# Expert-weight loads and the per-pair filler transfers issued from ScalarE's DMA queue instead of SyncE's, with the last two fillers at other places in the step order

### What is the reference?

```python
x = _layernorm(x + _attn(x, x, x, ..., causal=True), ln1_g, ln1_b)
x = _layernorm(x + _attn(x, ctx, ctx, ..., causal=False), ln2_g, ln2_b)
x = _layernorm(x + _moe(x, rw, rb, w1, b1, w2, b2), ln3_g, ln3_b)

def _moe(x, rw, rb, w1, b1, w2, b2):
    router_weights = jax.nn.softmax(xf @ rw + rb, axis=-1)
    topw, topi = jax.lax.top_k(router_weights, K)
    topw = jax.nn.softmax(topw, axis=-1)
    combine = jnp.zeros((T, E)).at[jnp.arange(T)[:, None], topi].add(topw)
    h = jax.nn.gelu(jnp.einsum('td,edf->etf', xf, w1) + b1[:, None, :], approximate=False)
    eo = jnp.einsum('etf,efd->etd', h, w2) + b2[:, None, :]
    return jnp.einsum('etd,te->td', eo, combine).reshape(x.shape)
```

### What does the change do?

The steps "fill", "first_layer" (load of `w1`) and "second_layer" (load of `w2`) leave SyncE's instruction stream and stand in ScalarE's, with the same waits, transfers and semaphores. The 16 per-pair filler transfers move; the seventeenth, which fills the spare region in `load_late`, stays on SyncE. For pairs 0 to 5 the step keeps its place in ORDER. In FINAL the filler of pair 6 moves from behind `(MOE, "slot_output", 0, 8)` to behind `(CA, "turn_context", 0, 7)`, and the filler of pair 7 from behind `(MOE, "slot_output", 0, 11)` to behind `(CA, "restore", 0, 7)`.

```diff
--- before.py
+++ after.py
@@ FINAL
-            (SA, "restore", 1, 7), (CA, "turn_context", 0, 7), (CA, "scores", 3, 6), (MOE, "second_layer", 0, 0),
+            (SA, "restore", 1, 7), (CA, "turn_context", 0, 7), (RT, "fill", 0, 6), (CA, "scores", 3, 6),
+            (MOE, "second_layer", 0, 0), ...
...
-            (MOE, "rows", 0, 7), (CA, "restore", 0, 7), (MOE, "rows", 0, 8), (MOE, "slot_output", 0, 4),
+            (MOE, "rows", 0, 7), (CA, "restore", 0, 7), (RT, "fill", 0, 7), (MOE, "rows", 0, 8),
...
-            (MOE, "slot_turn", 0, 11), (MOE, "slot_hidden", 0, 10), (MOE, "slot_output", 0, 8), (RT, "fill", 0, 6),
+            (RT, "choose", 0, 7), (MOE, "slot_turn", 0, 11), (MOE, "slot_hidden", 0, 10), (MOE, "slot_output", 0, 8),
...
-            (MOE, "slot_hidden", 0, 13), (MOE, "slot_output", 0, 11), (RT, "fill", 0, 7), (MOE, "slot_turn", 0, 15),
+            (MOE, "slot_hidden", 0, 13), (MOE, "slot_output", 0, 11), (MOE, "slot_turn", 0, 15),
@@ block.sync
-            def fill(k, p, u):
-
-                if after_pair(p):
-                    sp.wait_ge(r.s_disp, p * 64)
-                for e in (0, EXPERTS // 2):
-                    regions = dispatched.rearrange("(e p q n) w -> p q e (n w)", e=EXPERTS + 1, q=P, n=2)
-                    sp.dma_start(regions[bass.ds(p, 1), :, e:e + EXPERTS // 2].rearrange("o q e w -> (o q) e w"),
-                                 filler[:, :, :].rearrange("q (o n) w -> q o (n w)", o=1).to_broadcast([P, EXPERTS // 2, 2 * ROW])).then_inc(s_filled, 16)
...
-            def first_layer(k, n, u):
-
-                sp.wait_ge(SA.s_s1_ps, PAIRS * 8)
-                sp.dma_start(w1, moe["w1"].rearrange("e d f -> d e f")).then_inc(s_w1, 16)
-
-            def second_layer(k, n, u):
-
-                sp.wait_ge(SA.s_s2_ps, PAIRS * 8)
-                sp.dma_start(w2.rearrange("p e c d -> p (e c) d"), moe["w2"].rearrange("e (c f) d -> f (e c) d", c=FC)).then_inc(s_weights, 16)
@@ block.scalar
+            def fill(k, p, u):
+
+                if after_pair(p):
+                    act.wait_ge(r.s_disp, p * 64)
+                for e in (0, EXPERTS // 2):
+                    regions = dispatched.rearrange("(e p q n) w -> p q e (n w)", e=EXPERTS + 1, q=P, n=2)
+                    act.dma_start(regions[bass.ds(p, 1), :, e:e + EXPERTS // 2].rearrange("o q e w -> (o q) e w"),
+                                 filler[:, :, :].rearrange("q (o n) w -> q o (n w)", o=1).to_broadcast([P, EXPERTS // 2, 2 * ROW])).then_inc(s_filled, 16)
+
+            def first_layer(k, n, u):
+
+                act.wait_ge(SA.s_s1_ps, PAIRS * 8)
+                act.dma_start(w1, moe["w1"].rearrange("e d f -> d e f")).then_inc(s_w1, 16)
+
+            def second_layer(k, n, u):
+
+                act.wait_ge(SA.s_s2_ps, PAIRS * 8)
+                act.dma_start(w2.rearrange("p e c d -> p (e c) d"), moe["w2"].rearrange("e (c f) d -> f (e c) d", c=FC)).then_inc(s_weights, 16)
```

More of the change, by code:

```diff
@@ L342, in build @@
             (RT, "number", 0, 5), (CA, "shift", 0, 6), (CA, "scores", 2, 6), (MOE, "count", 0, 0),
-            (SA, "restore", 1, 7), (CA, "turn_context", 0, 7), (CA, "scores", 3, 6), (MOE, "second_layer", 0, 0),
-            (CA, "weights", 0, 6), (SA, "turn_heads", 0, 7), (SA, "mix", 3, 7), (CA, "shift", 1, 6),
-            (MOE, "table", 0, 0), (CA, "mix", 0, 6), (SA, "restore", 2, 7), (MOE, "rows", 0, 0),
+            (SA, "restore", 1, 7), (CA, "turn_context", 0, 7), (RT, "fill", 0, 6), (CA, "scores", 3, 6),
+            (MOE, "second_layer", 0, 0), (CA, "weights", 0, 6), (SA, "turn_heads", 0, 7), (SA, "mix", 3, 7),
+            (CA, "shift", 1, 6), (MOE, "table", 0, 0), (CA, "mix", 0, 6), (SA, "restore", 2, 7), (MOE, "rows", 0, 0),
             (SA, "restore", 3, 7), (SA, "norm", 0, 7), (CA, "weights", 1, 6), (CA, "weights", 2, 6),
@@ L362, in build @@
             (RT, "number", 0, 6), (MOE, "slot_turn", 0, 7), (CA, "weights", 2, 7), (CA, "mix", 1, 7),
-            (MOE, "rows", 0, 7), (CA, "restore", 0, 7), (MOE, "rows", 0, 8), (MOE, "slot_output", 0, 4),
[L364 to L370, removed]
-            (MOE, "slot_turn", 0, 11), (MOE, "slot_hidden", 0, 10), (MOE, "slot_output", 0, 8), (RT, "fill", 0, 6),
+            (MOE, "rows", 0, 7), (CA, "restore", 0, 7), (RT, "fill", 0, 7), (MOE, "rows", 0, 8),
+            (MOE, "slot_output", 0, 4), (CA, "weights", 3, 7), (CA, "mix", 2, 7), (MOE, "slot_hidden", 0, 6),
+            (CA, "restore", 1, 7), (MOE, "slot_output", 0, 5), (CA, "mix", 3, 7), (CA, "restore", 2, 7),
+            (MOE, "slot_turn", 0, 8), (MOE, "rows", 0, 9), (CA, "turn_heads", 0, 7), (MOE, "slot_output", 0, 6),
+            (MOE, "rows", 0, 10), (CA, "restore", 3, 7), (MOE, "slot_hidden", 0, 7), (MOE, "slot_turn", 0, 9),
+            (CA, "turn_heads", 1, 7), (MOE, "rows", 0, 11), (MOE, "rows", 0, 12), (CA, "norm", 0, 7),
+            (CA, "norm", 1, 7), (MOE, "rows", 0, 13), (MOE, "slot_hidden", 0, 8), (MOE, "slot_hidden", 0, 9),
+            (MOE, "slot_output", 0, 7), (MOE, "slot_turn", 0, 10), (RT, "route", 0, 7), (RT, "gate", 0, 7),
+            (RT, "choose", 0, 7), (MOE, "slot_turn", 0, 11), (MOE, "slot_hidden", 0, 10), (MOE, "slot_output", 0, 8),
             (RT, "second", 0, 7), (MOE, "slot_hidden", 0, 11), (MOE, "slot_turn", 0, 12), (MOE, "slot_output", 0, 9),
@@ L526, in rows @@
                 load(n)
-            iterations({"fill": fill, "turn": turn, "fetch": fetch, "spread_keys": spread_keys, "spread_terms": spread_terms, "first_layer": first_layer, "second_layer": second_layer, "rows": rows})
+            iterations({"turn": turn, "fetch": fetch, "spread_keys": spread_keys, "spread_terms": spread_terms, "rows": rows})
             sp.wait_ge(s_spare, 16)
@@ L897, in slot_hidden @@
                                    bias=b1[:, bass.ds(expert * FC + c, 1)]).then_inc(s_gelu, 1)
-            iterations({"route": route, "gate": gate, "second": second, "turn": turn, "turn_context": turn_context, "project": project, "project_keys": project_keys, "spread_terms": spread_terms, "shift": shift, "weights": weights, "mix": mix, "turn_heads": turn_heads, "bias_columns": bias_columns, "slot_hidden": slot_hidden})
+            iterations({"fill": fill, "first_layer": first_layer, "second_layer": second_layer, "route": route, "gate": gate, "second": second, "turn": turn, "turn_context": turn_context, "project": project, "project_keys": project_keys, "spread_terms": spread_terms, "shift": shift, "weights": weights, "mix": mix, "turn_heads": turn_heads, "bias_columns": bias_columns, "slot_hidden": slot_hidden})
             act.wait_ge(s_table, EARLY_OPS + KEPT_OPS + LATE_OPS)
```

### What does the profiler show before the change?

One profiled execution on the slowest core, in us unless ns is written; L12 is line 12 of the kernel. 1 busy time (PEld: TensorE's weight loads), 2 busy tenths in 40 slices (PEclk: granted clock), 3 DMA queues, 4 the chain that ended last, 5 costly groups with the idle time before them and its releaser, 6 DMA issues.

```text
span 460.3 us, 8815 instructions
## 1 busy us (share of the span) xinstructions
PE 376.5 (82%) x2122; PEld 254.0 (55%) x2122; DVE 313.0 (68%) x1071; ACT 292.1 (63%) x664; POOL 157.7 (34%) x196
## 2 busy tenths in 40 slices
PE   4587889999999899899999976988697678999600
PEld 2335546646546555555556543447456667999600
DVE  7335666788788688788788777656736663566446
ACT  3174598698698489569779665657956713555314
POOL 8323131232432342422522532322143153445522
PEclk9679899999999899899999998599979878999955
DMA  7612224313423432430460447612433012121053
GB/s 204 159 62 63 54 46 103 114 39 84 146 50 78 127 73 54 129 97 12 100 167 1 110 131 246 170 36 66 105 114 95 19 54 76 53 63 29 14 182 91
DMA packets 33002, 41.59 MB, mean 90 GB/s; under 512 B 4795, under 2 KB 24112, under 8 KB 32953
## 3 DMA queue, kind: packets, MB, share of 16 engines
q1 hardware_dynamic: 30680, 36.79, 30.2%
q0 software_dynamic: 2272, 4.24, 2.9%
HBM read 13.66 MB, written 14.79 MB: 62 GB/s over the span
## 4 chain that ended last, share of the span: by engine, by line
PE 58%; DVE 15%; issue 9%; ACT 6%; POOL 4%; DMA 3%; SPq 1%; DVEq 1%; another core or an unknown queue 0%; ACTq 0%; POOLq 0%
PE bank L672 11%; PE bank L767 7%; PE bank L754 7%; PE bank L659 5%; PE bank L683 5%; PE bank L640 4%; PE bank L604 3%; PE bank L639 3%; POOL dispatched L1258 3%; PE bank L605 2%; PE bank L696 2%; ACT sa_qm L837 2%; DVE ca_nm L977 2%; PE bank L647 2%; DMA sa_pt<-results 2%
## 5 line engine op out<-in xcount | busy, mean ns | idle before, releaser
L896 ACT ACTIVATE sa_us<-bank,expert_b 128x128 f32<-128x128 f32 x156 | 44.6, 369 | 39.2 <-PE bank L754 24.0
L1238 POOL TENSOR_SCALAR_AFFINE_SELECT sa_pt<-sa_pt 128x512 f32<-128x512 f32 x64 | 39.5, 642 | 68.0 <-ACT sa_pt L845 67.8
L1263 POOL DMA_INDIRECT results<-sa_us,sa_pt x39 | 40.3, 1033 | 65.2 <-DVE sa_us L1173 57.8
L977 DVE TENSOR_REDUCE sa_nm<-bank 128x4 f32<-128x512 f32 x64 | 41.7, 682 | 13.3 <-PE bank L640 12.6
L754 PE MATMUL bank<-xsT,sa_pt 128*128 128x128 f32 x312 | 46.1, 296 | 3.9 <-DVE xsT L1160 2.2
L767 PE MATMUL bank<-sa_over_qm,sa_us 128*128 x312 | 46.0, 294 | 3.4 <-ACT sa_us L896 2.3
L837 ACT CAST sa_qm<-bank 8x512 fp32r<-8x512 f32 x64 | 36.9, 576 | 16.7 <-PE bank L647 15.5
L754 PEld LDWEIGHTS bank<-xsT,sa_pt 128*128 128x128 f32 x312 | 41.5, 207 | 7.0 <-DVE xsT L1160 4.2
L767 PEld LDWEIGHTS bank<-sa_over_qm,sa_us 128*128 128x128 f32 x312 | 40.7, 204 | 5.2 <-issue 4.7
L845 ACT ACTIVATE ca_pt<-bank 77x512 f32<-77x512 f32 x64 | 34.6, 596 | 11.4 <-PE bank L659 10.8
L845 ACT ACTIVATE sa_pt<-bank 128x512 f32<-128x512 f32 x64 | 34.8, 596 | 10.1 <-PE bank L659 10.0
(11 more groups left out here) (216 smaller groups left out, 849.1 us busy)
## 6 DMA issues: line engine op xcount, KB each, us to landing
dispatched<-filler SPq DMA_DIRECT2D x17, 520.0 KB, 4.3
sa_km<-sa_ku SPq DMA_DIRECT2D x32, 128.0 KB, 2.4
sa_qm<-sa_qu SPq DMA_DIRECT2D x32, 96.0 KB
ca_qm<-ca_qu SPq DMA_DIRECT2D x32, 96.0 KB
sa_pt<-dispatched SPq DMA_DIRECT2D x39, 65.0 KB
ca_km<-ca_ku SPq DMA_DIRECT2D x32, 77.0 KB, 2.1
sa_over_km<-in_e_w SPq DMA_DIRECT2D x1, 2048.0 KB, 8.5
sa_pt<-results SPq DMA_DIRECT2D x8, 256.0 KB, 5.5
```

The costliest lines, as they stand in the source:

```text
L896: act.activation(hid[n % 2][:, c, :], bank[b][:, P * (c if n < EARLY else c % 2):][:, 0:P], ACT.Gelu, bias=b1[:, bass.ds(expert * FC + c, ...
L977: dve.tensor_reduce(k.nm[:, u, g, :], bank[home_of(p)[k, "scores", u][g % 2]][:, :].rearrange("q (j n) -> q j n", j=J)[:, :, 0:k.keys], AX ...
L1263: pool.indirect_dma_start(out=results, out_offset=bass.IndirectOffsetOnAxis(ap=xs[n % RING][:, P:P + 1].bitcast(I32), axis=0), in_=ys[n % ...
```

### How fast was the old version?

| | |
|---|---|
| median of 3 runs | 460.65 us (460.38 to 462.34) |
| profiled execution, its own time | 462.04 us |
| its span in the profile | 460.3 us, mean granted TensorE clock 0.914 |
| TensorE busy | 376.5 us, 82% |
| VectorE busy | 313.0 us, 68% |
| ScalarE busy | 292.1 us, 63% |
| GpSimd busy | 157.7 us, 34% |
| SyncE waits for scatters ahead of fillers (L458) | 29.5 us, 5 times, longest 6.1 |
| transfers from filler to `dispatched`, all from SyncE's queue | 17 of 520 KB, median 4.3 us from issue to landing |

### What did the forecast say?

The prediction took TensorE to bound the loop over pairs, busy 33.35 of 35 us. Loops 14, filler 6 in the final part 3, first filler and weight issues 1: 18 us over 460.65, so 478 us, range 467 to 488.

### What happened to the run time?

Change in run time: +8.5%.

The changed kernel takes 496.17 us, median of 10 runs (494.08 to 498.04), against 460.85 us for the kernel before in the same comparison (453.46 to 462.74, 10 runs). The ratio is 1.0848, 95% interval 1.0785 to 1.091: slower by 35 us between the medians, outside the predicted range and twice the predicted loss. All ratios here compare fast runs alone, without the runs of a kernel that lie over 1.5% above its fastest, and the kernel before has several of these; so a ratio can be higher than the quotient of the two medians. The profiled execution took 495.75 us, with a span of 494.0 us at a mean granted clock of 0.885.

What follows compares the result with a forecast made beforehand.

Steps and rivals of the forecast that it cites:

- Direction and cause: Five later loops: the filler's wait, free on SyncE, blocks ScalarE's evictions, so ScalarE resumes 4.75 us late; slower 0.90.
- The size of a loop's loss: Five later loops: TensorE loses 3.2 us, its own idle takes back part, leaving 2.8 us each, 14 us in all.
- The first victim: Loop over pairs: the output projection reading the late eviction would run at about 156.2 instead of 153.03 us.
- The idle time that takes something back: Loop over pairs: TensorE's own idle takes back part of its 3.2 us loss, leaving 2.8 us.
- The issues: At each later filler in the loops: two issues take 0.94 us after the wait, so ScalarE resumes at 155.85 us.
- The final part: After the loops: filler 6 costs 3 us, filler 7 net zero; first filler and weight issues add 1 us.
- filler 7: Final part: scatters it waits for start some 2 us earlier, the filler costs ScalarE some 2 us, net zero.
- filler 6: Final part: ScalarE resumes near 294.8 us, where it began at 291.08; 3.7 us late, of which 3 counted.
- the first filler and the weights: First filler and weight loads: their issues on ScalarE add 1 us.
- The sum: Whole kernel: 14 + 3 + 1 = 18 us over 460.65, so 478 us.
- SyncE gains nothing: In the loops: SyncE gains nothing from losing the wait, because its next spread has to wait for VectorE anyway.
- The other side, at 457 us: ScalarE's 7 us idle per loop absorbs the waits, half of GpSimd's 7.42 us returns in the final part; faster 0.05.

### Why the prediction had the right cause and half the size

The main cause of the measured 35 us is the wait for the landed scatters ahead of the fillers of pairs 1 to 5, which now stands in ScalarE's in-order stream ahead of evictions that TensorE needs. With this wait alone added to ScalarE, and all transfers left on SyncE, the kernel took 483.79 us, 1.0584 times the kernel before (458.04 us in the same comparison). With all transfers on ScalarE but the fillers of pairs 0 to 5 placed behind casts that ScalarE is still at when the scatters land, it took 466.81. The loss sits between the scatters of pair 0 and those of pair 5, five stretches with one such filler each: 203.24 us against 173.88, which is 29.4 of the 33.7 us by which the profiled span grew. (Two further kernels with unchanged loops took 171.36 and 173.72 us for the five, so a figure per loop is good to about 0.5 us.)

- **Direction and cause: right.** The prediction said that a wait that is free on SyncE would block ScalarE for 4.75 us in each of five loops. The changed kernel shows ScalarE idle 5.45 us at such a filler, of which 0.59 stood there before, so 4.9 us, and five waits of TensorE for the copy `ca_oT`, 21.6 us together. By the Trainium skill's page "DMA: Bandwidth & Descriptors", section "Anatomy of one DMA — SWDGE (gpsimd) path", the DMA engines do not wait on semaphores, and any such wait happens on the issuing sequencer before dispatch; the trace agrees, with ScalarE idle for 4.42 us before it starts its two issues of 0.94 us together.
- **The size of a loop's loss: wrong, and this is the step that failed.** It was put at 2.8 us per loop, 14 in all: TensorE stands for 3.2 us, and its other idle time takes 0.4 back. Measured were 5.9 us per loop: TensorE stands for 4.3, other idle time takes 0.8 back, and 2.35 come from a slower clock that the prediction left out.
  - *The first victim.* The prediction took the output projection, at 153.03 us in the kernel before, as the first instruction to be held up. In fact the second half of the context matmuls ahead of it waits too: it writes the PSUM bank that the late copy frees. In the kernel before it ran without a pause in a group of eight that started at 151.00; in the changed kernel TensorE stops in the middle of this group for 4.28 us, not 3.2.
  - *The idle time that takes something back.* It was larger than the 0.4 us subtracted, which by itself would have made the loss smaller than forecast. The five new waits are 21.6 us, and TensorE's time not busy grew by 17.6, so 4.0 us came back, 0.8 per loop; its waits for VectorE's `ca_y`, for one, fell from 3.2 to 1.5 us.
  - *The clock, which the prediction left out.* The same 834 matmuls were busy 169.68 us instead of 157.93. Behind the pause the granted clock was 0.50, that is 1.2 GHz, for 6 us, and four matmuls took 1.98 us where the same form had just taken 1.08. That is 11.75 us, 2.35 per loop, nearly as large as a whole predicted loop. The wait alone, without a transfer, gave 169.73 us for these 834, and the fillers placed later gave 156.73, so the slower clock comes and goes with the pause.
- **The issues.** The prediction counted 0.94 us per filler as lost. It was lost only behind a wait that ScalarE spends idle: the change with the wait alone had 198.78 us in the five stretches, the full change 203.24, which is 4.5 for ten issues. Where ScalarE was still at the casts ahead of the wait when the scatters landed, the same issues ran beside them, and the stretches took 171.99 us, as unchanged loops do. The page "DMA: Bandwidth & Descriptors" of the Trainium skill, section "Issuing engines are not separate DMA queues", says that DMAs issued from scalar, sync or gpsimd run on the same 16 engines and that issuing from several saves only the time to initiate them. The trace agrees as far as landing goes: the fillers landed after a median of 4.1 us from ScalarE's queue, 4.3 from SyncE's.
- **The final part: too low by about 1.5 us, and wrong for filler 7.** Predicted were 3 us for filler 6, zero for filler 7, and 1 for the first filler and the weights. With only the last two fillers and the weight loads on ScalarE, the kernel took 464.49 us, and the stretches that hold the two fillers grew by 5.3 us (85.51 against 80.18), in the full change by 5.6. Up to the scatters of pair 6, with filler 6, it was 1.9 us in the full change; from there to those of pair 7, with filler 7, it was 3.7. At filler 7 ScalarE's idle time grew by 2.6 us (4.54 against 1.98), near the 2 forecast; what failed is that earlier scatters of pair 6 would give this back. They came 51.38 us after those of pair 5 instead of 49.45, later and not 2 us earlier, and GpSimd's idle time ahead of them only fell from 7.42 to 6.38. The weights alone had 460.2 us, ratio 1.0092 (1.0058 to 1.0127), with medians 2.2 us apart and no stretch of the trace that shows a loss.
- **The sum.** 18 us over 460.65 is 478.65, where the prediction gave 478; this changes nothing.
- **SyncE gains nothing: right.** Its wait of 29.5 us for the scatters went, and its wait for VectorE's `ca_ku` rose from 31.6 to 95.6 us.
- **The other side, at 457 us, did not come.** ScalarE has 7 us of idle time per loop, but in the kernel before only 0.59 us of it stood between the step ahead of the filler and the eviction that TensorE waits for, and a wait of 5 us doesn't fit there.

### What carries over to other kernels?

A transfer that waits for something can stand for nothing on an engine that does no other work, and cost its full wait on an engine in the critical chain: compare the time at which the new engine runs out of work ahead of the step with the time at which the wait ends, not only its share of idle time. The first instruction held up may be one that writes the same PSUM bank and reads nothing of the late copy. Here a place five steps later, behind casts that were still running at the landing, took back 29 of 35 us with the transfers on the same queue. And where TensorE is nearly always busy, a pause of some microseconds is to be priced with what the clock costs behind it.

### What did the hardware show that was not expected?

With TensorE busy throughout, the granted clock was 1.00 (2.4 GHz). The pause of 4.28 us was followed by 6 us at 0.50 (1.2 GHz), although TensorE was busy for 5.5 of them. Behind the other four pauses of 4.2 to 4.5 us the clock of the next 6 us was 0.50, 0.55, 0.50 and 0.50. Over the five this added 11.75 us of TensorE busy time to 17.6 us of time not busy. The Trainium skill's page "TensorE: Matmul & The Clock Gate", section "What's actually happening", says that the throttled clock is the default and that activity releases it; the trace agrees, with 0.50 from 162 to 168 us, behind the pause, and 0.96 from 168 to 172.

Behind shorter pauses it went either way. Around a wait of 1.66 us the kernel before reads (TensorE's timeline, then the busy times by stretch, with the granted clock third from the end):

```profile
155.08 1.68 PE L683 MATMUL bank<-cst,ca_us 128*128 128x128 f32 x8 [1.66 <-DVE ca_y L1015]
156.00:159.00 3.00, 3.00 (x12) 2.22 (x11) 2.19 (x7) 0.00 (x0) 0.40 (x1) 0.53 1.02 335
```

At the same place the kernel with only the weight loads moved reads:

```profile
153.59 1.09 PE L683 MATMUL bank<-cst,ca_us 128*128 128x128 f32 x8 [1.58 <-DVE ca_y L1025]
154.60:157.60 3.00, 2.81 (x19) 2.26 (x18) 2.54 (x9) 0.31 (x2) 0.31 (x1) 1.00 1.03 340
```

The same eight matmuls take 1.68 us at a clock of 0.53 and 1.09 us at 1.00, with the same filler transfer running beside them (335 and 340 GB/s), so the transfer is not what lowers the clock. In the kernel before, the two loops with such a pause took 37.4 and 37.8 us at a clock of 0.95, and two without one 34.9 and 35.2 us at 1.00; in the other kernel the two loops with the pause took 36.2 and 36.5 us at 1.00. What decides behind a short pause is not shown.
